# The seam between a Mamba layer and a mixture of experts: expert weights issued ahead of the fourth kept row, and routing chains of small VectorE operations written as five wide ones

## What was changed

SyncE's loop over experts and kept rows is split in three: the first three kept rows, then the weights of all eight experts, then the fourth kept row with its wait. On VectorE, loops with one operation for each expert, each operation followed by a wait for its own end, are written as operations over all eight experts with broadcast operands. The compare with the expert's number reads the first eight entries of `slot` (0, 1, 2, ...) in place of a constant. The three-operand sum for `place` is written as two sums of two.

```diff
-            for n in range(max(E, KEPT)):
-                if n < KEPT:
-                    at = (FIRST_KEPT + n) * P
-                    if n < KEPT_RING:
-
-                        sp.wait_ge(r_turned, KEPT - RING + n + 1)
-                    else:
-
-                        sp.wait_ge(y_made, n - KEPT_RING + 1)
-                    sp.dma_start(xg[:, n % KEPT_RING], t["x1"][at:at + P, :]).then_inc(kept_loaded[n % KEPT_RING], 16)
-                if n < E:
-                    sp.dma_start(w13[:, n], t["w13"][n]).then_inc(w_loaded, 16)
-                    sp.dma_start(w2[:, n], t["w2"][n]).then_inc(w_loaded, 16)
+            def load_kept(n):
+
+                at = (FIRST_KEPT + n) * P
+                if n < KEPT_RING:
+                    sp.wait_ge(r_turned, KEPT - RING + n + 1)
+                else:
+                    sp.wait_ge(y_made, n - KEPT_RING + 1)
+                sp.dma_start(xg[:, n % KEPT_RING], t["x1"][at:at + P, :]).then_inc(kept_loaded[n % KEPT_RING], 16)
+
+            for n in range(KEPT_RING):
+                load_kept(n)
+            for n in range(E):
+                sp.dma_start(w13[:, n], t["w13"][n]).then_inc(w_loaded, 16)
+                sp.dma_start(w2[:, n], t["w2"][n]).then_inc(w_loaded, 16)
+            for n in range(KEPT_RING, KEPT):
+                load_kept(n)
...
+            each = [P, E, NT]
             for c in range(TOPK):
-                for e in range(E):
-                    then(dve.tensor_scalar(hot[:, c, e], chosen[:, c], float(e), None, ALU.is_equal))
+                then(dve.tensor_tensor(hot[:, c], chosen[:, c].unsqueeze(1).to_broadcast(each),
+                                       slot[:, 0:E].unsqueeze(2).to_broadcast(each), ALU.is_equal))
...
-            for e in range(E):
-                then(dve.tensor_scalar(place[:, e], edge[:], size[:, e:e + 1], None, ALU.is_lt))
+            then(dve.tensor_tensor(place[:], edge[:].unsqueeze(1).to_broadcast(each), size[:].unsqueeze(2).to_broadcast(each), ALU.is_lt))
...
-            for e in range(E):
-                then(dve.scalar_tensor_tensor(place[:, e], route_ps[:, e * NT:(e + 1) * NT], starts[:, e:e + 1], base[:, e],
-                                              ALU.add, ALU.add))
+            then(dve.tensor_tensor(base[:], base[:], starts[:].unsqueeze(2).to_broadcast(each), ALU.add))
+            then(dve.tensor_tensor(place[:], route_ps[:, 0:E * NT].rearrange("p (e i) -> p e i", e=E), base[:], ALU.add))
...
-                for e in range(E):
-                    then(dve.tensor_scalar(past[:, e], slot[:], ends[:, e:e + 1], None, ALU.is_ge))
+                slots = [P, E, MOE_TILES]
+                then(dve.tensor_tensor(past[:], slot[:].unsqueeze(1).to_broadcast(slots), ends[:].unsqueeze(2).to_broadcast(slots), ALU.is_ge))
```

## The program it belongs to

```
x = _layernorm(x + mamba(x))                       # (8, 512, 512)
xt = x.reshape(4096, 512)
scores = sigmoid(xt @ gate_w.T)                    # 8 experts
top_scores, top_idx = top_k(scores, 2)
top_scores = top_scores / (sum(top_scores) + 1e-20) * 2.5
combine = sum(one_hot(top_idx, 8) * top_scores[..., None], axis=1)
h = einsum('td,edh->eth', xt, w1)                  # w1, w3: (8, 512, 352)
u = einsum('td,edh->eth', xt, w3)
y = einsum('eth,ehd->etd', silu(h) * u, w2)        # w2: (8, 352, 512)
routed = einsum('etd,te->td', y, combine)
shared = silu(xt @ sw1) * (xt @ sw3) @ sw2
x = _layernorm(x + routed + shared)
```

## Where the time went without the edit

| what | us |
|---|---|
| median of 3 timed runs (2978.29 to 2987.96) | 2984.97 |
| profiled execution, time of its own | 2986.94 |
| its span | 2985.2 |
| second block's first DMA issue, on the chain of waits | 2189.43 |
| expert loop's first transpose of a tile | 2292.62 |
| landing of xg transfers issued between 2250 and 2300, min / median / max | 3.3 / 6.8 / 7.3 |

### Its profile

How to read it: one execution, slowest core, us unless ns; L and a number is a source line. 1 busy time by engine, 2 the same in 40 slices (tenths; PEclk the granted TensorE clock), 3 DMA queues, 4 the chain that set the end, 5 groups by cost and what they waited for, 6 DMA issues and landing times. The chain is left out here.

```text
span 2985.2 us, 31042 instructions
## 1 busy us (share of the span) xinstructions
PE 2409.1 (81%) x9769; PEld 1441.7 (48%) x9769; DVE 2023.4 (68%) x2349; ACT 1725.5 (58%) x2702; POOL 1990.2 (67%) x750
## 2 busy tenths in 40 slices
PE   7678777987887798788779878886867999999940
PEld 2344544554454455445445544554545665566520
DVE  2688988988888799889879888898853111111137
ACT  4767786787778678777867777777510112211212
POOL 0988997998889799889979887999700111111136
PEclk9789899999999999999999999998868999999975
DMA  3444554445455445545454455545345111221148
GB/s 120 158 159 147 177 174 152 160 162 181 150 178 162 157 153 183 174 147 186 160 165 156 164 175 163 169 159 179 128 160 234 67 64 64 68 67 64 64 134 295
DMA packets 188606, 446.48 MB, mean 150 GB/s; under 512 B 21784, under 2 KB 21912, under 8 KB 187160
## 3 DMA queue, kind: packets, MB, share of 16 engines
q1 hardware_dynamic: 158208, 373.70, 37.8%
q0 software_dynamic: 10800, 35.40, 3.8%
q10 hardware_dynamic: 19440, 35.40, 3.1%
HBM read 400.00 MB, written 44.42 MB: 149 GB/s over the span
## 5 line engine op out<-in xcount | busy, mean ns | idle before, releaser
L957 DVE TENSOR_TENSOR_SCAN v<-ps,v 128x512 f32<-128x512 f32 x1024 | 1198.1, 1206 | 128.6 <-ACT ps L662 125.3
L462 POOL TENSOR_TENSOR v<-du,b_bc 128x2048 f32<-128x2048 f32 x256 | 1160.6, 4542 | 123.0 <-PE ps L842 108.5
L662 ACT ACTIVATE ps<-delta,a_neg 128x512 f32<-128x512 f32 x1024 | 693.1, 691 | 361.9 <-DVE v L957 359.8
L795 PE MATMUL ps<-xn_t,w_in 128*128 128x512 f32 x1024 | 524.4, 661 | 180.6 <-DVE u L917 116.3
L842 PEld LDWEIGHTS ps<-ident,v 128*128 128x128 f32 x4096 | 489.9, 146 | 205.0 <-issue 136.2
L842 PE MATMUL ps<-ident,v 128*128 128x128 f32 x4096 | 541.0, 282 | 52.6 <-POOL v L470 44.8
L470 POOL TENSOR_TENSOR v<-v,c_bc 128x1024 f32<-128x1024 f32 x160 | 378.7, 2367 | 106.7 <-DVE v L957 106.7
L1205 POOL DMA_INDIRECT xg<-x_dram,got x71 | 67.3, 948 | 567.3 <-PE moe_ps L1285 476.7
L965 DVE TENSOR_TENSOR v<-v,ps 128x1024 f32<-128x1024 f32 x352 | 420.5, 1194 | 20.1 <-ACT ps L670 20.0
L795 PEld LDWEIGHTS ps<-xn_t,w_in 128*128 128x128 f32 x1024 | 207.4, 213 | 427.2 <-issue 232.5
L1294 PE MATMUL moe_ps<-w,xt 128*128 (+1 forms) x1200 | 373.3, 465 | 1.8 <-ACT xt L1383 1.5
(11 more groups left out here) (175 smaller groups left out, 2483.2 us busy)
## 6 DMA issues: line engine op xcount, KB each, us to landing
b_bc<-bc_rows_dram SPq DMA_DIRECT2D x256, 512.0 KB, 4.5
c_bc<-bc_rows_dram SPq DMA_DIRECT2D x512, 256.0 KB, 3.7
w_in<-w_in_dram SPq DMA_DIRECT2D x128, 256.0 KB, 2.9
y_rows_dram<-y ACTq DMA_DIRECT2D x71, 256.0 KB, 2.0
w<-w_dram SPq DMA_DIRECT2D x9, 1408.0 KB, 12.9
w_f<-w_f_dram SPq DMA_DIRECT2D x42, 256.0 KB, 6.1
x_in<-x_dram SPq DMA_DIRECT2D x8, 1024.0 KB, 7.5
acc<-x_dram SPq DMA_DIRECT2D x8, 1024.0 KB, 8.0
```

The costliest lines, as they stand in the source:

```text
L462: pool.tensor_tensor(v[:, k % RING_V], du[:, GW * g:GW * (g + 1)].unsqueeze(2).to_broadcast(each), b_bc[:, k % RING_BC].unsqueeze(1).to_br ...
L662: act.activation(da_ps[s % RING_DA][:], delta[:, blk], ACT.Exp, scale=a_neg[:, blk, state:state + 1]).then_inc(da_made, 1)
L795: last = pe.matmul(bank[:], w_in[:, n % W_RING, c], xn_t[:, c, :], start=c == 0, stop=c == KC - 1)
L957: dve.tensor_tensor_scan(h, da_ps[s % RING_DA][:], h, 0.0, ALU.mult, ALU.add).then_inc(scanned, 1)
```

## Expected

Two paths, routing chain to first gather and expert weights, were taken to bound the seam ahead of the expert loop. 6 + 5.6 + 0.7, some 12.5 us, plus 0 to 3 us for clock, taken as 14 us: 2971 us, range 2963 to 2979 us.

## On the chip

The edit hardly moved the run time (-0.34%).

| | before | after |
|---|---|---|
| median of the timed runs, us | 2982.9 (8 runs) | 2972.16 (8 runs) |
| profiled execution's span, us | 2985.2 | 2970.2 |
| first score search on VectorE (line of `dve.max`), us | 2197.21 | 2195.20 |
| first transpose of the expert loop, us | 2292.62 | 2277.66 |
| between these two: the seam, us | 95.41 | 82.46 |

The ratio is 0.9966, with a 95% interval of 0.9955 to 0.9977: 10.7 us less by the medians, 6.9 to 13.4 us by the interval. In the two traces the seam is 12.95 us shorter. The other 2.0 us of the difference of the spans lie ahead of the seam, in work that the change doesn't touch (the second block's first DMA issue comes at 2189.43 us before and at 2187.18 us after), and nothing is gained or lost behind the seam.

What follows compares the result with a forecast made beforehand.

Steps and rivals of the forecast that it cites:

- The gate of the loop: Ahead of the loop's first transpose: weights end last before; moved ahead they end near 2250 us and the first gather decides.
- The contention that was feared: Weight stream against kept rows' loads, or early output rows against first gathers: could take back 2 to 5 us.
- The size of that term: First gather issued at 2282.96 us, landing in 3.3 us: first transpose near 2286.5 us, 6 us earlier.
- The routing chain: VectorE ahead of the list: wide compares, edge compares and sums save 2.5, 1.7 and 1.35 us, 5.6 us in all.
- The owners' chain: On VectorE, delaying the last kept sum: about 0.7 us more gained.
- TensorE's clock: At the list: a shorter idle ahead of it may keep the clock up, for 0 to 3 us.
- The forecast's way to be slower: Denser work ahead costs granted clock in the expert loop, 0.96 for 1.00: 23 us more, 2994 us; slower 0.03.

## Review

### Why the prediction was right

The main cause of the measured 10.7 us (2982.9 to 2972.16 us) is a shorter seam ahead of the expert loop, 95.41 us before and 82.46 us after in the profiled executions. Both halves of the change carry it. With the new order of the loads alone the seam was 5.50 us shorter (ratio 0.9973, 0.9959 to 0.9987); with the wide operations alone it was 6.11 us shorter (0.9970, 0.9959 to 0.9981). The traces share out the gain, and not the medians: by these the halves gave 9.0 and 8.4 us, together more than the whole, but they were timed against another set of runs of the kernel before, whose median was 2987.21 us and not 2982.9 us.

- The gate of the loop. The prediction said that the weights end last before, and the first gather after. It was so: TensorE's wait of 12.15 us for the weights became one of 5.85 us for the gather. The weights end at about 2243.5 us, 34 us early; the forecast of 2250 us was some 7 us late, which cost nothing because it is off the path. The contention that was feared between the weights' stream and the kept rows' loads didn't show: the first three of these landed in 3.3 to 5.1 us, and in 5.4 to 14.1 us in the kernel before, where weights were issued between them.
- The size of that term. Forecast 6 us, from 3.3 us for the gather's landing; measured 5.46 us (9.66 to 4.20 us from issue to transpose). The gather took 3.95 us to land, and 3.91 us with the loads' order alone. The 3.3 us stood ahead of the prediction as the least landing of the transfers issued between 2250 and 2300 us, but that was the plain load of the fourth kept row, at 2257.83 us; the first four gathers, issued while the weights' stream ran, landed in 6.6 to 7.3 us. As the size of a gather it holds for the loop, where gathers landed in 3.1 to 3.6 us in the kernel before, and not for the first gather. Of what is left, about 0.24 us may be the first gather's own issue on GpSimd, 1.19 us and not 0.95 us as in the loop. SyncE begins to issue twelve loads of output rows at 2274.68 us, 1.2 us behind the first gather, and the three gathers that were issued among them landed in 5.9 to 7.4 us; whether the loads slow the first one too wasn't tested.
- The routing chain, VectorE's operations from the compares to the start of the list. Forecast 5.6 us, measured 5.67 us by the operations (3.47 to 0.91, 2.21 to 0.46, 2.28 to 0.92 us). An operation of 32 elements for each partition took 0.18 us (compare with a constant), 0.24 us (edge compare) or 0.25 us (sum of three), and one of 256 took 0.42 to 0.43 us: eight times the elements for 1.7 to 2.3 times the time, so a large part of a small operation is a cost that doesn't grow with its elements. The Trainium skill, "VectorE: DVE Perf Modes", section "The TRN2 errata", tells of a fixed cost for each instruction that reads SBUF: "a single large tile pays it once; many small tiles pay it per-tile". Its formula for an fp32 add of two tensors, (N+151)/0.96 ns, gives 424 ns for 256 elements as an estimate from that page; the trace agrees, with 0.43 and 0.42 us for the two adds.
- Why the chain counted at all, although the weights ended last. The release of five experts' loads was itself the first kept sum, which stands behind the routing chain. With the wide operations alone that sum started 6.68 us earlier, and the weights' landing moved with it, less 0.57 us that the stretch behind it grew. In the changed kernel the same chain goes by the last kept sum to the gather. The prediction put the weights' gain and the chain's side by side and added them, without saying that the chain moved the weights as well; the sum holds, since each half shortens another piece of one series.
- The owners' chain, the operations that find each tile's expert and stand ahead of the last kept sum on VectorE. Forecast 0.7 us, measured 0.86 us: with its compare alone made narrow again, third to last kept sum took 5.01 us and not 4.15 us. It shows only with the weights out of the way, which is why the halves sum to 5.50 + 6.11 = 11.61 us where the whole is 12.95 us: 0.86 us of the owners and 0.57 us of the slower weights' stretch are the difference, to 0.1 us.
- TensorE's clock. Forecast 0 to 3 us, with 1.5 us taken. From the start of the list to the first kept sum it is 28.95 us before and 28.75 us with the loads' order alone, and 27.80, 27.84 and 27.90 us in the three kernels with wide routing: about 1 us. The granted clock over the first three parts of the list is 0.50 (1.2 GHz throughout) before, and 0.59 after. The first part ran in 3.69 us after TensorE had stood idle for 4.47 us (3.69 us after 4.66 us with the loads' order alone), and in 2.00 to 2.18 us after 1.83 to 1.95 us in the three with wide routing (granted clock 0.89 in the kernel after). Of these 1.5 to 1.7 us some 0.9 us stay, as TensorE then waits 0.40 to 0.57 us for VectorE's operands of the second part. The second part ran in 3.69 us again, at 1.2 GHz (granted clock 0.50), and from its start to the first kept sum it is 25.23 to 25.32 us with wide routing and 25.47 and 25.27 us without, so the rest gained next to nothing; only the place of the slow stretch moves. The second kept tile's up products took 7.02 us in the kernel after and 5.40 and 5.46 us in the other two with wide routing, and the first tile's down products behind them 2.74 us where the other two took 3.39 and 3.46 us. The Trainium skill, "TensorE: Matmul & The Clock Gate", Part 1, holds that the default is the throttled state and that activity releases it, between 1.2 and 2.4 GHz; the slow start after the longer idle agrees. What set the fall after dense work was begun isn't shown here.
- The total. Forecast 14 us from 2984.97 us, 2971 us; measured 2972.16 us. The terms forecast, 6 + 5.6 + 0.7 and 1.5 for the clock, make 13.8 us (the first three are 12.3 us and were rounded up to 12.5 us). The terms measured in the traces, 5.46 + 5.67 + 0.86 + about 1, make the 12.95 us of the seam within 0.1 us. The mis-sized terms are the gather's and the clock's, about 0.5 us too large each. That the time came within 1.2 us of the forecast is luck in part: the gain was 3.3 us smaller than forecast, but the kernel before also came out 2.1 us faster over 8 runs than the 2984.97 us from which the forecast was taken. The gain is 0.34% with an interval of 0.23% to 0.45%, so the runs leave open whether it is over the 0.3% for which the forecast gave a chance of 0.78. The rest from 12.95 down to 10.7 us isn't explained by any term; the interval of 6.9 to 13.4 us holds the 12.95 us of the traces, so the runs show no more than their own spread there. The forecast's way to be slower, a lower clock in the expert loop, did not come: the granted clock of the loop is 1.00 in both, and it is 692.58 and 692.54 us from its first transpose to the end.

### What to carry to other kernels

A wait in a DMA-issuing program holds back every load behind it in that program, also those that don't need it: put loads without a condition ahead of the first one that waits for computed data, and look in the trace for a stretch of idle DMA (here 2225.4 to 2257 us) that ends with such a release. When a load is last on the path, ask what released its issue: a chain of small dependent operations can be on the path through it, so that shortening the chain pays before the load is moved and still pays after. Chains of 32-element operations with a wait after each are worth writing as one broadcast operation wherever they are on the path: here 32 small operations, the owners' left out, became five, for 5.7 us.

### What the runs showed of the hardware that had not been expected

SyncE's issues became slow when many large loads were queued: the first ten loads of weights took 0.43 to 0.56 us each to issue, the last six 2.14 to 2.55 us. Timeline of the kernel after, SyncE:

```profile
2204.08 0.48 SPq L1148 DMA_DIRECT2D w<-w_dram  x1
2204.60 2.53 SPq L1147 DMA_DIRECT2D w<-w_dram  x1
2207.18 2.21 SPq L1148 DMA_DIRECT2D w<-w_dram  x1
...
2216.37 2.55 SPq L1148 DMA_DIRECT2D w<-w_dram  x1
2249.17 0.33 SPq L1142 DMA_DIRECT2D xg<-x_dram  x1
```

It happened with the new order of the loads alone too (2.14 to 2.57 us), and with the owners' compare narrow (2.14 to 4.12 us for the last five, 1.19 us for the one before), and not in the old order with wide operations (at most 0.58 us for the weights after the first). The pace is near that of the stream itself: the last six loads, 6.7 MB, were issued in 14.3 us, an estimated 467 GB/s, while the DMA engines moved 426 GB/s. Here it cost nothing, as SyncE was free at 2218.9 us and the fourth kept row's load was released only at 2249.17 us. A load behind the six in the program could not have been issued ahead of 2218.9 us; what that costs wasn't tested.
